# A transformer block on eight cores: identity and mask made on GpSimd, key weights loaded first, other loads moved, zeros in the waits, narrow stacks on 128 rows

## The chip, the cores and the metric

The kernel runs on all eight cores of one Trainium2 chip, each with two of the sixteen batches and no exchange between them. The metric is the device time of the slowest core, in microseconds, as the median over runs.

## What is computed

```python
# x, ctx: (16, 256, 256); D=256, 16 heads of 16; 8 experts, top 2
def mha(xq, xk, xv, Wq, bq, Wk, bk, Wv, bv, Wo, bo, causal):
    q = einsum('bsd,hde->bhse', xq, Wq) + bq;  k = ... ;  v = ...
    scores = einsum('bhqe,bhke->bhqk', q, k) / sqrt(16)      # causal: upper triangle masked
    return einsum('bhqk,bhke->bhqe', softmax(scores), v) @ Wo + bo
n = layernorm(x)
h = mha(n, n, n, ..., causal=True)                # layer A
x = x + mha(h, ctx, ctx, ..., causal=False)       # layer B
f = layernorm(x)
s = f @ W_gate + b_gate                           # two best of eight, their values are the weights
x = x + sum_e w_e * (relu(f @ W1[e] + b1[e]) @ W2[e] + b2[e])
```

## The kernel before

Each core holds two batches (q = 0, 1) of 256 tokens. All products are made in full fp32 precision by splitting each operand into a high part (fp32r, the copy is made on ScalarE) and a low part (the difference, made on VectorE or GpSimd) and multiplying high by high, high by low and low by high. So a product of 256x256 by 256 (`product`, L878) is 12 matmuls, a half (`half_product`, L886) is 6.

Attention. For each batch and layer there is a unit (0, 1: layer A; 2, 3: layer B). A score S(g) of one head is two matmuls (L1042), and VectorE takes its row maxima (L706 and L709 with the causal mask from `cst`, L702 without). After eight heads the job `mt` transposes the maxima into a row which ScalarE stores as a further row of the stacked queries by a DMA (L551). Then the score is made again, transposed and shifted by its maximum, T(n) (L1055), ScalarE takes the exponential (L544), for layer A GpSimd sets the masked half to zero (`affine_select`, L513), and four heads at a time are multiplied by the values (`values`, L1076; the values carry columns of ones for the denominator). `hd` and `ot` transpose heads back and forth (L997, L1003). The stacked queries and keys (`stack_q`, `stack_k`) are written by DMAs from staging tiles, six for a unit's keys (L365), three for its queries (L389, the first ones from ScalarE's queue, L563).

The order is written out by hand, in places called ticks (-19 to 102). Tables say at which tick what runs: `S_START` and `T_START` for the scores, `VALUES_AT` for the value groups (group 0 to 7 is layer A), `JOBS_AT` for all other products on TensorE (`xt` transposes the normalised x, `k1`, `q1`, `v1` first keys, queries, values, `k2`, `v2` those of the context, `fold` and `foldb` fold Wo1 into Wq2, `q2` the second queries, `wo` the output, `w1`, `w2` the experts, `gate`, `gt`, `wt`, `bw` the gate and the experts' second biases), `SPLITS_AT` for ScalarE's weight splits (the low part follows a tick later, on GpSimd if in `POOL_SPLITS`), `LOADS_AT` for the weight pairs that SP loads. Every engine walks through the ticks in order, with its own part of each, and waits for semaphores in that order. An engine that waits at one tick does nothing of a later one. A job named in `LATE` is evacuated from PSUM a tick later. `WARM_UP` and `WARM_AFTER` are products of zeros of 512 columns (L868), on TensorE at the start and behind the ticks named.

Three banks of PSUM serve the jobs, in turn (five after the last score); a bank is free when its last job is evacuated. Weight buffers: two pairs lie early in `prob`, then two places take turns (`raw_own`, `sums`), so SP's loads from the fifth pair on wait until the pair two before is split (L332 to L334).

Places that the argument names:
- L401: both first weights (WQ1, WK1) in one load; L402, L408: identity, then mask and expert numbers loaded; L409, L410: rows (biases along columns) and fold weights loaded at the start.
- L442: root of the variance on GpSimd; L446 to L456: its memsets of the blocks and of `stack_k`; a unit's key DMAs wait for them (`minus_set`, L354).
- L518 to L541: a ScalarE split of a weight waits for its load (L524), and where it overwrites an older weight, for the last product with that one:

```python
for later, name, count in ((WK2, "k1", 2 * B), (WV2, "v1", B), (WO2, "q1", 2 * B)):   # L525
    if WEIGHTS[n] == ("att", later):
        act.wait_ge(done[name], count)
```

- L657 to L662: ScalarE's copy of the context (`CTX_SPLIT`) waits for its load and for the first products of that batch.
- L458 to L469: `split_gate` on GpSimd waits for the gate weights and the second biases.
- L980 and L1016: the gate's transposes over 8 rows, and the bias product over 24 rows.

## Time and profile before

| what | us |
|---|---|
| median of three runs (163.75 to 166.62) | 164.51 |
| the profiled execution | 163.76 |
| its span, on the slowest core (4) | 162.0 |
| spans of the eight cores | 158.8 to 162.0 |
| TensorE busy in the span | 148.4 |
| VectorE, ScalarE, GpSimd busy | 104.9, 93.6, 73.2 |

The profile is one execution, shown for its slowest core; the 1.8 us between its span and its time lie outside the program's instructions. The time of the next kernel is compared with the median. Times in the rows further below are microseconds from the start of the span. Engines: PE is TensorE's products, PEld its weight loads, DVE VectorE, ACT ScalarE, POOL GpSimd, SP the engine that issues most DMAs; "SPq" and "ACTq" are the issues.

### The profile page before, as it was taken

Reading aid. Unit: us, or ns where it says so; the run is one execution under the profiler, and the core shown is the slowest. Engines: PE = TensorE matmul, PEld = TensorE weight load, DVE = VectorE, ACT = ScalarE, POOL = GpSimd, SP = SyncE. Lnnn points to the kernel's source line nnn. Section 1 sums busy time; section 2 is a strip of 40 time slices with the busy share of each in tenths; the row PEclk is TensorE's granted clock in tenths of the full one; section 3 lists DMA queues with packets and bytes.
Section 4 is the critical chain, followed back from the end, with each engine's and each line's share of the span. In section 5 each row is a group of like instructions: output and inputs, shape, how many; then the busy total and the mean of one; then the engine's idle time right before and its main releaser. Section 6 shows DMA issues by size and latency. Waiting matters only on the chain.

```text
span 162.0 us, 3395 instructions; the slowest of 8 cores (158.8 to 162.0 us)
## 1 busy us (share of the span) xinstructions
PE 148.4 (92%) x1220; PEld 128.7 (79%) x1220; DVE 104.9 (65%) x324; ACT 93.6 (58%) x186; POOL 73.2 (45%) x89
## 2 busy tenths in 40 slices
PE   6969869849979999999999999999999999999991
PEld 5759659838758788768868775889999999999990
DVE  5477549948899936998698756315766737542442
ACT  7444433555866978646697668694433544646330
POOL 8778823597896975606000001036333433633500
PEclk9999999995999999999999999999999999999999
DMA  3895979952243635751410000000000000200001
GB/s 100 194 270 161 282 169 298 308 198 49 89 151 116 196 130 192 259 155 52 164 36 0 2 6 2 0 0 4 0 0 4 2 0 0 69 0 0 0 4 65
DMA packets 15324, 15.10 MB, mean 93 GB/s; under 512 B 1771, under 2 KB 14411, under 8 KB 15307
## 3 DMA queue, kind: packets, MB, share of 16 engines
q1 hardware_dynamic: 14795, 14.03, 29.4%
q10 hardware_dynamic: 512, 0.85, 1.6%
q8 instruction: 10, 0.16, 0.5%
q14 instruction: 7, 0.06, 0.1%
HBM read 7.98 MB, written 0.52 MB: 52 GB/s over the span
## 4 chain that ended last, share of the span: by engine, by line
PE 69%; DMA 11%; DVE 7%; SPq 4%; ACT 3%; issue 2%; ACTq 0%; DVEq 0%
PE g_bank L878 22%; PE s_bank L878 11%; PE t_bank L1055 9%; PE s_bank L1042 8%; PE o_bank L1076 8%; DMA prob<-in_ctxT 4%; DMA prob<-in_watt 4%; PE g_bank L886 4%; DMA sums<-in_w 3%; SPq L365 3%; DVE mx L702 2%; PE g_bank L997 2%; SPq L389 1%; PE g_bank L1003 1%; DVE w_down L672 1%
## 5 line engine op out<-in xcount | busy, mean ns | idle before, releaser
L544 ACT ACTIVATE prob<-t_bank 128x384 f32<-128x384 f32 (+1 forms) x64 | 32.8, 543 | 11.0 <-PE t_bank L1055 9.4
L1042 PE MATMUL s_bank<-stack_k,stack_q 128*128 128x256 f32 x128 | 29.6, 317 | 5.1 <-DVE mx L709 3.1
L1042 PEld LDWEIGHTS s_bank<-stack_k,stack_q 128*128 128x128 f32 x128 | 20.2, 195 | 10.8 <-DVE mx L709 3.7
L1055 PE MATMUL t_bank<-stack_q,stack_k 128*128 128x256 f32 x128 | 26.6, 299 | 0.4 <-DMA stack_q<-mrow 0.3
L518 POOL TENSOR_TENSOR staging_q<-raw_own,staging_q 128x512 fp32r<-128x512 f32 x10 | 12.9, 1293 | 23.1 <-ACT staging_q L618 22.9
L702 DVE TENSOR_REDUCE mx<-s_bank 128x2 f32<-128x512 f32 x32 | 20.7, 685 | 2.7 <-PE s_bank L1042 2.5
L1055 PEld LDWEIGHTS t_bank<-stack_q,stack_k 128*128 128x128 f32 x128 | 20.0, 197 | 2.6 <-ACT prob L544 1.6
L878 PE MATMUL g_bank<-act_t,w_up 128*128 128x256 f32 x132 | 17.7, 285 | 0.0
L878 PEld LDWEIGHTS g_bank<-act_t,w_up 128*128 128x128 f32 x132 | 16.5, 191 | 0.7 <-issue 0.4
L513 POOL TENSOR_SCALAR_AFFINE_SELECT prob<-prob 128x256 f32<-128x256 f32 x32 | 13.7, 444 | 4.6 <-ACT prob L544 4.3
L1076 PE MATMUL o_bank<-prob,val 128*32 128x256 f32 (+1 forms) x256 | 15.4, 358 | 0.0
L709 DVE CUSTOM_DVE_ANT_0 s_bank<-s_bank,cst 128x256 f32<-128x256 f32 x32 | 14.8, 463 | 0.0
L442 POOL TENSOR_TENSOR rstd<-rstd,power 128x2 f32<-128x2 f32 x4 | 2.8, 699 | 25.9 <-DVE rstd L684 25.9
L793 DVE SCALAR_TENSOR_TENSOR sums<-g_bank,wexp,sums 128x256 f32<-128x256 f32 x20 | 8.7, 479 | 8.2 <-PE g_bank L878 8.0
L868 PE MATMUL o_bank<-staging_q 128*128 128x512 f32 x32 | 10.9, 479 | 1.4 <-POOL staging_q L446 1.4
L886 PE MATMUL g_bank<-act_t,w_att 128*128 128x256 f32 x72 | 10.1, 285 | 2.0 <-DVE act_t L731 2.0
L878 PE MATMUL g_bank<-w_down,staging_q 128*128 128x256 f32 x84 | 11.4, 285 | 0.0
L886 PEld LDWEIGHTS g_bank<-act_t,w_att 128*128 128x128 f32 x72 | 9.1, 190 | 2.8 <-DVE w_att L672 1.7
L518 POOL TENSOR_TENSOR o_t<-x_in,o_t 128x512 fp32r<-128x512 f32 x5 | 6.4, 1290 | 10.4 <-ACT o_t L618 10.4
L613 ACT ACTIVATE raw_own<-g_bank,bias 128x256 f32<-128x256 f32 x14 | 5.9, 471 | 8.5 <-PE g_bank L878 7.1
L706 DVE CUSTOM_DVE_ANT_0 s_bank<-s_bank,cst 128x128 f32<-128x128 f32 x32 | 9.6, 301 | 1.5 <-PE s_bank L1042 1.1
L878 PEld LDWEIGHTS g_bank<-w_down,staging_q 128*128 128x128 f32 x84 | 10.6, 192 | 0.0
(152 smaller groups left out, 285.4 us busy)
## 6 DMA issues: line engine op xcount, KB each, us to landing
stack_k<-w_down SPq DMA_DIRECT2D x24, 128.0 KB, 2.7
sums<-in_w SPq DMA_DIRECT2D x4, 512.0 KB, 4.5
raw_own<-in_w SPq DMA_DIRECT2D x4, 512.0 KB, 4.0
prob<-in_watt SPq DMA_DIRECT2D x3, 512.0 KB, 6.5
stack_q<-staging_q SPq DMA_DIRECT2D x12, 128.0 KB, 2.1
stack_q<-staging_q ACTq DMA_DIRECT2D x3, 256.0 KB, 4.4
stack_q<-staging_q SPq DMA_DIRECT2D x3, 256.0 KB, 3.4
x_in<-in_x SPq DMA_DIRECT2D x2, 256.0 KB, 4.3
```

Of the source, the lines that this page charges most:

```text
L513: nc.gpsimd.affine_select(out=diagonal, in_=diagonal, compare_op=ALU.is_ge, fill=0.0, base=0, pattern=[[0, 2], [1, P]], channel_multiplier ...
L518: nc.gpsimd.tensor_tensor(hid[number % HIDDEN][:, LO], relu[number % HIDDEN][:], hid[number % HIDDEN][:, HI], ALU.subtract).then_inc(hid_l ...
L544: nc.scalar.activation(prob[:, h % HALF, low:], t_bank[n % 2][:, low:], ACT.Exp, scale=HD ** -0.5) \
L702: nc.vector.tensor_reduce(mx[q][:, :, col:col + 1], s[:, :].rearrange("p (c k) -> p c k", c=2), AX.X, ALU.max).then_inc(max_done, 1)
L706: nc.vector.tensor_tensor_reduce(out=s[:, 0:P], in0=s[:, 0:P], in1=cst[:, CAUSAL + P:CAUSAL + 2 * P], scale=1.0, scalar=-3e38, op0=ALU.add ...
L709: nc.vector.tensor_tensor_reduce(out=s[:, S:2 * S], in0=s[:, S:2 * S], in1=cst[:, CAUSAL:CAUSAL + 2 * P], scale=1.0, scalar=-3e38, op0=ALU ...
L868: nc.tensor.matmul(o_bank[:], zeros[:, 0:P], zeros, start=True, stop=True)
L878: last = nc.tensor.matmul(g[:, o * D:(o + 1) * D], still[:, a, c, o * P:(o + 1) * P], moving[:, b, c, :], start=(c == 0 and a == b), stop= ...
L886: last = nc.tensor.matmul(g[:, 0:S], weights[:, a, c, o * P:(o + 1) * P], data[:, b, c, :], start=(c == 0 and a == b), stop=(c == C2 - 1 a ...
L1042: return nc.tensor.matmul(s_bank[g % 2][:, c * S:(c + 1) * S], stack_q[q][:, at(h), c * P:(c + 1) * P], stack_k[q][:, at(h), h % 2, :], st ...
L1055: return nc.tensor.matmul(t_bank[n % 2][:, col:col + S], stack_k[u % B][:, at(h), h % 2, c * P:(c + 1) * P], stack_q[u % B][:, at(h), :], ...
L1076: last = nc.tensor.matmul(o_bank[32 * i:32 * i + 32, lo:base + S], val[q][:, c, h, :], src, start=(c == 0), stop=(c == 1), skip_group_chec ...
```

## The change

At the start the identity and the causal mask are no longer loaded but made on GpSimd, only the expert numbers are loaded. WK1 is loaded alone and first, WQ1 behind it with a semaphore of its own; the order of the two is swapped in `WEIGHTS` too. The rows for the first values are loaded alone; the other two rows come with the gate weights at tick 8, the fold weights at tick 11 into `res2`. `fold` and `foldb` move from tick -3 to 23 and 20. Five more weights have their low part made on GpSimd. Other jobs, value groups, splits and loads have new ticks, and there are fewer zero products at the start and more behind it. The stacks of the bias product and the transposed gate take all 128 rows, padded with zeros.

The diff, cut to its core (the waits and names that follow from it are left out):

```diff
@@ -74,27 +74,27 @@
 
 
 
-S_START = (0, 9, 17, 25, 43, 53, 63, 71)
-T_START = (13, 22, 30, 41, 58, 66, 75, 84)
+S_START = (0, 9, 17, 27, 43, 53, 63, 71)
+T_START = (13, 22, 30, 41, 57, 65, 75, 84)
 BOTH_HALVES = (0, 1)
-WARM_UP = 20
-WARM_AFTER = {-19: 6, 3: 1, 4: 1, 5: 1, 6: 1, 7: 1, 8: 1}
+WARM_UP = 14
+WARM_AFTER = {-19: 8, -4: 1, -3: 4, -2: 8, -1: 5, 0: 1, 2: 2, 3: 1, 4: 2, 5: 3, 6: 2, 7: 1, 8: 1, 10: 1, 11: 3, 13: 1, 15: 1, 16: 3, 17: 1, 18: 1}
 S_AT = {start + i: 8 * m + i for m, start in enumerate(S_START) for i in range(HALF)}
 T_AT = {start + i: 8 * m + i for m, start in enumerate(T_START) for i in range(HALF)}
 
 
 
 JOBS_AT = {
-    -19: [("xt", 0)], -5: [("k1", 0)], -4: [("k1", 1)],
-    -3: [("q1", 0), ("q1", 1), ("xt", 1), ("foldb", 0), ("fold", 0)], -1: [("k1", 2), ("k1", 3)],
-    1: [("v1", 0)], 3: [("q1", 2)], 4: [("q1", 3)], 6: [("v1", 1)],
-    9: [("mt", 0)], 10: [("k2", 0)], 11: [("k2", 1)], 17: [("mt", 1)], 25: [("mt", 2)], 27: [("hd", 0)],
-    29: [("ot", 0)], 32: [("hd", 1)], 34: [("mt", 3), ("ot", 1), ("k2", 2)], 35: [("q2", 0)],
-    37: [("k2", 3), ("q2", 1)], 40: [("v2", 0)], 46: [("hd", 2)], 49: [("ot", 2)], 54: [("mt", 4), ("hd", 3)],
-    56: [("ot", 3)], 58: [("q2", 2)], 60: [("q2", 3)], 61: [("v2", 1), ("mt", 5)], 70: [("hd", 4)], 72: [("mt", 6)],
-    73: [("ot", 4)], 76: [("hd", 5)], 78: [("ot", 5)], 80: [("mt", 7), ("wo", 0)], 87: [("ht", 0), ("hd", 6)],
-    90: [("w1", 0), ("ot", 6)], 91: [("gate", 0), ("w1", 1)],
-    92: [("w1", 2), ("gt", 0), ("w2", 0), ("w1", 3), ("w2", 1), ("w1", 4), ("hd", 7), ("w2", 2), ("ot", 7), ("w2", 3)],
+    -19: [("xt", 0)], -7: [("k1", 0)], -6: [("k1", 1)], -4: [("q1", 0), ("q1", 1)],
+    -2: [("xt", 1)], -1: [("k1", 2), ("k1", 3)], 1: [("v1", 0)], 2: [("q1", 2)], 3: [("q1", 3)], 7: [("v1", 1)],
+    8: [("mt", 0)], 9: [("k2", 0), ("k2", 1)], 17: [("mt", 1)], 20: [("foldb", 0)], 23: [("fold", 0)],
+    25: [("mt", 2)], 27: [("hd", 0)], 29: [("ot", 0)], 32: [("hd", 1)], 33: [("ot", 1)], 35: [("q2", 0), ("mt", 3)],
+    36: [("v2", 0)], 40: [("k2", 2), ("k2", 3)], 41: [("q2", 1)], 47: [("hd", 2)], 49: [("ot", 2)], 53: [("mt", 4)],
+    54: [("hd", 3)], 56: [("ot", 3)], 58: [("q2", 2)], 60: [("q2", 3)], 61: [("v2", 1), ("mt", 5)], 70: [("hd", 4)],
+    71: [("mt", 6)], 73: [("ot", 4)], 76: [("hd", 5)], 78: [("ot", 5)], 80: [("mt", 7), ("wo", 0)],
+    87: [("hd", 6), ("ht", 0)], 90: [("w1", 0), ("ot", 6)], 91: [("gate", 0), ("w1", 1)],
+    92: [("w1", 2), ("gt", 0), ("w2", 0), ("w1", 3), ("w2", 1), ("w1", 4), ("hd", 7), ("w2", 2), ("ot", 7),
+         ("w2", 3)],
     93: [("w1", 5), ("wt", 0), ("wo", 1)], 95: [("bw", 0)], 96: [("w1", 6)],
     97: [("w2", 4), ("w2", 5), ("ht", 1), ("w1", 7), ("w2", 6), ("gate", 1), ("w1", 8), ("gt", 1), ("w2", 7),
          ("w1", 9), ("w1", 10), ("w2", 8), ("w1", 11), ("wt", 1), ("w2", 9)],
@@ -105,34 +105,35 @@
 JOBS = [(t, name, number) for t in sorted(JOBS_AT) for name, number in JOBS_AT[t]]
 
 VALUES_AT = {
-    21: [0], 24: [1], 29: [2], 30: [3], 35: [4], 42: [5], 48: [6], 52: [7], 62: [8], 68: [9], 73: [10], 74: [11],
-    83: [12], 85: [13], 88: [14], 92: [15],
+    21: [0], 25: [1], 28: [2], 30: [3], 37: [4], 43: [5], 49: [6], 51: [7], 62: [8], 68: [9], 72: [10], 74: [11],
+    82: [12], 85: [13], 89: [14], 92: [15],
 }
 
 
-WEIGHTS = [("att", n) for n in (WQ1, WK1, WV1, WK2, WV2, WO2)] + [(m, e) for e in range(E) for m in ("up", "down")]
+WEIGHTS = [("att", n) for n in (WK1, WQ1, WV1, WK2, WV2, WO2)] + [(m, e) for e in range(E) for m in ("up", "down")]
 ATT_PAIRS = 3
-EARLY_SPLITS = 2
-POOL_SPLITS = {3, 5, 6, 7, 8, 9, 10, 13, 15, 17, 18, 19}
+EARLY_SPLITS = 1
+POOL_SPLITS = {2, 3, 4, 5, 6, 7, 8, 9, 10, 11, 13, 14, 15, 16, 17, 18, 19}
 LOWS_LATER = 1
 SPLITS_AT = {
-    -3: [2], 2: [3], 8: [4, 5], 9: [6], 12: [7], 15: [8], 18: [9], 20: [10], 21: [11], 27: [12], 29: [13], 32: [14],
-    34: [15], 38: [16, 17], 54: [18], 56: [19], 59: [20], 67: [21],
+    -19: [1], -5: [2], -1: [3], 4: [4, 5], 9: [6, 7], 14: [8], 16: [9], 19: [10], 20: [11], 27: [12], 29: [13],
+    31: [14], 36: [15], 38: [16], 39: [17], 50: [18], 59: [19, 20], 67: [21],
 }
-LOADS_AT = {5: [3], 12: [4], 17: [5], 21: [6], 25: [7], 35: [8], 38: [9], 54: [10]}
-
-LN1_STATS, LN1_NORM = -5, -3
+LOADS_AT = {-3: [2], 4: [3], 8: [4], 14: [5], 20: [6], 22: [7], 25: [8], 48: [9], 55: [10]}
+
+LN1_STATS, LN1_NORM = -8, -5
 CTX_SPLIT = (3, 7)
-CTX_LOAD, GATE_SPLIT, B2_REST = -2, 10, 13
-FOLDED_BIAS = 15
-KEYS_FILL = (35, 56)
-RESIDUAL = (25, 30)
+ROWS_LOAD, FOLD_LOAD = -17, 11
+CTX_LOAD, GATE_LOAD = -3, 8
+GATE_SPLIT, B2_REST = 9, 17
+FOLDED_BIAS = 25
+KEYS_FILL = (33, 53)
+RESIDUAL = (23, 31)
 LN2_VAR, LN2_NORM = (84, 96), (85, 97)
 
 LATE = {
-    ("bw", 0), ("bw", 1), ("hd", 1), ("hd", 4), ("k1", 0), ("k1", 1), ("k1", 3), ("k2", 0), ("k2", 1), ("k2", 2),
-    ("ot", 2), ("ot", 6), ("ot", 7), ("q1", 2), ("q1", 3), ("q2", 1), ("q2", 3), ("v1", 0), ("v2", 0), ("v2", 1),
-    ("w2", 9), ("w2", 13), ("wo", 0), ("wo", 1),
+    ("bw", 0), ("bw", 1), ("fold", 0), ("hd", 4), ("k1", 0), ("k1", 1), ("mt", 0), ("mt", 1), ("mt", 2), ("mt", 3),
+    ("mt", 4), ("ot", 2), ("q1", 1), ("q1", 2), ("q1", 3), ("v1", 0), ("v2", 0), ("w2", 9), ("w2", 13), ("wo", 1),
 }
 FREE_TICK = max(S_AT) + 1
 TICKS = range(min(JOBS_AT), max(JOBS_AT) + 2)
...
@@ -193,8 +194,8 @@
         bias = sb("bias", [P, NBCOL], F32)
         q_bias = sb("q_bias", [P, 2, 2], F32)
         rows = sb("rows", [P, 3, D], F32)
-        b2_stack = sb("b2_stack", [3 * E, D], F32R)
-        wexp_stack = sb("wexp_stack", [3 * E, S], F32R)
+        b2_stack = sb("b2_stack", [P, D], F32R)
+        wexp_stack = sb("wexp_stack", [P, S], F32R)
         wexp_parts = [sb(f"wexp_parts{q}", [P, 2, 3 * E], F32R) for q in range(B)]
         cst = sb("cst", [P, NCONST], F32)
 
...
-        fold_raw = prob[:, B:B + 2, :].rearrange("p w (c n) -> p w c n", c=C2)
+        fold_raw = res2
         heads = sb("heads", [P, 4, S], F32)
         o_tok = sb("o_tok", [P, 2, S], F32)
...
@@ -341,8 +345,10 @@
                 sp.dma_start(ctx_raw, ctxT.rearrange("q (c p) s -> p q c s", p=P)).then_inc(ctx_loaded, DMA_INC)
 
             def load_fold():
-                sp.dma_start(fold_raw, watt[WO1T:WQO + 1].rearrange("w (c p) n -> p w c n", p=P)) \
-                    .then_inc(fold_in, DMA_INC)
+                sp.wait_ge(done["xt"], B)
+                for w in range(2):
+                    sp.dma_start(fold_raw[w][:], watt[WO1T + w].rearrange("(c p) n -> p c n", p=P)) \
+                        .then_inc(fold_in, DMA_INC)
...
@@ -398,16 +404,14 @@
                 sp.dma_start(out[q].rearrange("(t p) d -> p t d", p=P), acc[q]).then_inc(out_stored, DMA_INC)
 
             load_x(0)
-            load_weights(0)
-            sp.dma_start(cst[:, 0:P], const[:, 0:P]).then_inc(ident_in, DMA_INC)
+            sp.dma_start(raw_pair(0)[:, WK1], watt[WK1].rearrange("(c p) n -> p c n", p=P)).then_inc(w_in[0], DMA_INC)
             sp.dma_start(bias[:], bcol).then_inc(bias_in, DMA_INC)
+            sp.dma_start(raw_pair(0)[:, WQ1], watt[WQ1].rearrange("(c p) n -> p c n", p=P)).then_inc(queries_in, DMA_INC)
             sp.dma_start(q_bias[:, 0, :], bcol[:, BQ1:BQ1 + 2].rearrange("(w g) c -> g w c", w=PAIRS)) \
                 .then_inc(q_bias_in, DMA_INC)
             load_x(1)
+            sp.dma_start(cst[:, EXPERTS:NCONST], const[:, EXPERTS:NCONST]).then_inc(const_in, DMA_INC)
             load_weights(1)
-            sp.dma_start(cst[:, P:NCONST], const[:, P:NCONST]).then_inc(const_in, DMA_INC)
-            sp.dma_start(rows[:], brow.partition_broadcast(P)).then_inc(rows_in, DMA_INC)
-            load_fold()
             for tick in TICKS:
                 for _, name, number in jobs_at(tick - 1):
                     if name == "k1" and number % 2:
@@ -424,10 +428,15 @@
                             .then_inc(q_bias_in, DMA_INC)
                 if B2_REST == tick:
                     b2_rest()
+                if ROWS_LOAD == tick:
+                    sp.dma_start(rows[:, 0], brow[0].partition_broadcast(P)).then_inc(v_row_in, DMA_INC)
+                if FOLD_LOAD == tick:
+                    load_fold()
                 if CTX_LOAD == tick:
                     load_ctx()
-                    load_weights(2)
+                if GATE_LOAD == tick:
                     load_gate()
+                    sp.dma_start(rows[:, 1:3], brow[1:3].partition_broadcast(P)).then_inc(rows_in, DMA_INC)
                 for j in LOADS_AT.get(tick, ()):
                     load_weights(j)
...
@@ -462,10 +471,14 @@
                 nc.gpsimd.tensor_copy(wg_sb[:, HI], wg_raw[:]).then_inc(wg_split, 1)
                 pool.wait_ge(wg_split, 2)
                 nc.gpsimd.tensor_tensor(wg_sb[:, LO], wg_raw[:], wg_sb[:, HI], ALU.subtract).then_inc(wg_split, 1)
+                nc.gpsimd.memset(wexp_stack[:].bitcast(F32), 0.0).then_inc(padded, 1)
+                nc.gpsimd.memset(b2_stack[:].bitcast(F32), 0.0).then_inc(padded, 1)
                 pool.wait_ge(b2_in, DMA_INC)
-                nc.gpsimd.tensor_copy(b2_stack[:], heads[0:3 * E, 0, :]).then_inc(b2_split, 1)
+                pool.wait_ge(padded, 2)
+                nc.gpsimd.tensor_copy(b2_stack[0:3 * E, :], heads[0:3 * E, 0, :]).then_inc(b2_split, 1)
                 pool.wait_ge(b2_split, 1)
-                nc.gpsimd.tensor_tensor(heads[0:3 * E, 1, :], heads[0:3 * E, 0, :], b2_stack[:], ALU.subtract) \
+                nc.gpsimd.tensor_tensor(heads[0:3 * E, 1, :], heads[0:3 * E, 0, :], b2_stack[0:3 * E, :],
+                                        ALU.subtract) \
                     .then_inc(b2_split, 1)
 
             def residual(q):
@@ -477,13 +490,22 @@
 
             set_blocks()
             nc.gpsimd.memset(power[:], ROOT).then_inc(power_set, 1)
+            nc.gpsimd.memset(cst[:, IDENT:IDENT + P], 1.0).then_inc(ident_set, 1)
+            pool.wait_ge(ident_set, 1)
+            nc.gpsimd.affine_select(out=cst[:, IDENT:IDENT + P], in_=cst[:, IDENT:IDENT + P], compare_op=ALU.is_equal,
+                                    fill=0.0, base=0, pattern=[[1, P]], channel_multiplier=-1).then_inc(ident_set, 1)
+            nc.gpsimd.memset(cst[:, CAUSAL:CAUSAL + 2 * P], 0.0).then_inc(mask_set, 1)
+            pool.wait_ge(mask_set, 1)
+            nc.gpsimd.affine_select(out=cst[:, CAUSAL + P:CAUSAL + 2 * P], in_=cst[:, CAUSAL + P:CAUSAL + 2 * P],
+                                    compare_op=ALU.is_ge, fill=MASKED, base=0, pattern=[[-1, P]],
+                                    channel_multiplier=1).then_inc(mask_set, 1)
             set_zero(0, 0)
-            nc.gpsimd.memset(val[0][:], 1.0).then_inc(val_set[0], 1)
             root(ln1, 0)
             set_minus(0, 0)
             set_zero(0, 1)
             set_minus(0, 1)
             root(ln1, 1)
+            nc.gpsimd.memset(val[0][:], 1.0).then_inc(val_set[0], 1)
             set_minus(1, 0)
             set_minus(1, 1)
...
         def _(act):
             def weight_high(n):
-                act.wait_ge(w_in[n // 2], DMA_INC)
+                if WEIGHTS[n] == ("att", WQ1):
+                    act.wait_ge(queries_in, DMA_INC)
+                else:
+                    act.wait_ge(w_in[n // 2], DMA_INC)
                 for later, name, count in ((WK2, "k1", 2 * B), (WV2, "v1", B), (WO2, "q1", 2 * B)):
                     if WEIGHTS[n] == ("att", later):
...
                 elif n == 0:
                     act.wait_ge(ctx_split, B)
-                    act.wait_ge(done["foldb"], 1)
                 low = P if m // 2 < B else 0
                 nc.scalar.activation(prob[:, h % HALF, low:], t_bank[n % 2][:, low:], ACT.Exp, scale=HD ** -0.5) \
...
-                    nc.scalar.activation(gate_t, psum[0:E, 0:S], ACT.Identity, bias=bias[0:E, BG:BG + 1]) \
+                    nc.scalar.activation(gate_t, psum[:, 0:S], ACT.Identity, bias=bias[:, BG:BG + 1]) \
                         .then_inc(read[name], 1)
                 elif name == "mt":
                     if number >= 2:
                         act.wait_ge(mrow_in[number % 2], DMA_INC * (number // 2))
+                    elif number == 1:
+                        act.wait_ge(padded, 1)
...
@@ -942,17 +971,17 @@
                     last = product(g, w_att[:, ATT_PLACE[WV2]], act_t[number], False)
                 elif name == "fold":
 
-                    pe.wait_ge(fold_in, DMA_INC)
+                    pe.wait_ge(fold_in, 2 * DMA_INC)
                     for o in range(C2):
                         for c in range(C2):
-                            last = nc.tensor.matmul(g[:, o * D:(o + 1) * D], fold_raw[:, 0, c, o * P:(o + 1) * P],
-                                                    fold_raw[:, 1, c, :], start=(c == 0), stop=(c == C2 - 1))
+                            last = nc.tensor.matmul(g[:, o * D:(o + 1) * D], fold_raw[0][:, c, o * P:(o + 1) * P],
+                                                    fold_raw[1][:, c, :], start=(c == 0), stop=(c == C2 - 1))
...
-                                                cst[0:E, IDENT:IDENT + E], start=True, stop=True)
+                                                cst[:, IDENT:IDENT + E], start=True, stop=True)
                 elif name == "w1":
                     if number < E:
                         weights_split(pe, weight("up", number))
...
```

## Rows read from the trace of the kernel before

**Rows 1.** The page's slices of the span, 40 of 4.05 us, in tenths.

```profile
PE   6969869849979999999999999999999999999991
...
PEclk9999999995999999999999999999999999999999
```

**Rows 2.** The chain that ended last: start us, us, what.

```profile
1.31 6.54 DMA prob<-in_watt
...
18.68 7.28 DMA prob<-in_ctxT
...
29.61 4.67 DMA sums<-in_w
...
39.57 0.43 PE s_bank L1042 x2
...
54.26 0.24 PE s_bank L1042 x2
```

**Rows 3.** Timeline 0 to 22 us: start, us, engine, line, what [idle before].

```profile
1.38 7.04 PE L868 MATMUL o_bank<-staging_q 128*128 128x512 f32 x20 [1.38 <-POOL staging_q L446]
...
5.08 0.69 POOL L442 TENSOR_TENSOR rstd<-rstd,power 128x2 f32<-128x2 f32 x1 [1.09 <-DVE rstd L684]
...
5.81 0.88 DVE L689 SCALAR_TENSOR_TENSOR res<-x_in,mv,rstd 128x256 f32<-128x256 f32 x2 [0.88 <-POOL rstd L442]
...
9.45 1.80 POOL L451 MEMSET stack_k<- 64x2048 f32 x1
...
11.55 3.11 PE L886 MATMUL g_bank<-act_t,w_att 128*128 128x256 f32 x24 [1.31 <-DVE act_t L731]
...
13.82 4.82 SPq L365 DMA_DIRECT2D stack_k<-w_down  x6
...
15.27 1.01 PE L955 MATMUL g_bank<-bias,prob 128*128 128x1 f32 x8
...
16.14 1.97 PE L948 MATMUL g_bank<-prob 128*128 128x256 f32 x8
...
21.75 0.50 PE L1042 MATMUL s_bank<-stack_k,stack_q 128*128 128x256 f32 x2 [1.25 <-DMA stack_k<-w_down]
```

**Rows 4.** Timeline 34 to 48 us, columns as in rows 3.

```profile
34.30 0.63 ACT L533 ACTIVATE w_up<-sums 128x512 fp32r<-128x512 f32 x1 [2.67 <-DMA sums<-in_w]
...
35.00 1.27 POOL L506 TENSOR_TENSOR w_up<-sums,w_up 128x512 fp32r<-128x512 f32 x1
...
36.51 0.51 PE L1042 MATMUL s_bank<-stack_k,stack_q 128*128 128x256 f32 x2 [1.98 <-DVE mx L709]
...
37.48 0.97 POOL L513 TENSOR_SCALAR_AFFINE_SELECT prob<-prob 128x256 f32<-128x256 f32 x2
...
44.96 1.74 DVE L672 TENSOR_TENSOR w_down<-sums,w_down 128x512 fp32r<-128x512 f32 x1
...
47.50 0.47 PE L1042 MATMUL s_bank<-stack_k,stack_q 128*128 128x256 f32 x2 [0.81 <-DVE mx L709]
```

**Rows 5.** The page's costliest groups: busy us, mean ns; idle before.

```profile
L513 POOL TENSOR_SCALAR_AFFINE_SELECT prob<-prob 128x256 f32<-128x256 f32 x32 | 13.7, 444 | 4.6 <-ACT prob L544 4.3
```

**Rows 6.** Timeline 47 to 80 us of VectorE and of TensorE.

```profile
64.40 2.58 DVE L702 TENSOR_REDUCE mx<-s_bank 128x2 f32<-128x512 f32 x4 [0.75 <-PE s_bank L1042]
...
69.48 0.86 PE L1076 MATMUL o_bank<-prob,val 128*32 128x256 f32 x16
```

**Rows 7.** The chain again, in the experts' stretch.

```profile
110.47 0.54 PE g_bank L980 x4
...
111.00 3.06 PE s_bank L878 x24
...
123.56 0.43 PE s_bank L1016 x2
...
123.99 4.51 PE g_bank L878 x36
```

**Rows 8.** The page's DMA issues: KB each, us from issue to landing.

```profile
wg_raw<-in_wg SPq DMA_DIRECT2D x1, 8.0 KB, 7.8
```

28 lines of the change are left out of this document (17 added, 11 removed).

## The prediction

> **What bounds the kernel now.** I read the slices of the span first, then the chain of waits, then the timeline of the stretches in which the chain leaves TensorE. The slices [rows 1] show TensorE nearly full from the eleventh slice (40 us) on, with holes before it, and one slice (36 to 40 us) at the lower clock. The chain [rows 2] says the same: behind 43 us it runs almost only through TensorE; ahead of it, it passes three loads: the first weights (landed at 7.85), the context (25.96) and the first expert's weights (34.28). So the time is: when the dense stretch begins, plus TensorE's work in it, plus a fixed tail. A change pays if it starts the dense stretch earlier or takes products out of it; what it puts into it is paid in full.
>
> The sum is made against this execution: span 162.0 us, 1.8 us outside the span, 163.76 in all. That is 0.75 below the median of the three runs, 164.51.
>
> **The start.** Before, key weights wait behind query weights: one 512 KB load for both, then the query split on ScalarE and VectorE, and the first key product starts at 11.55 [rows 3]. Now the key weights come alone in 256 KB. Half the bytes land no earlier than half the pair's 6.54 us (4.6) and no later than the pair (7.85) [rows 2]; I take 5.8, a little below the middle, since only x is ahead of them; at 7.85 the low part would be ready at 9.2, which is no later than the first key product below. The 14 zero products in place of 20 end at 6.3 to 6.9 by the row of the 20, and the normalised x is ready at 5.81 + 0.88 = 6.69. So the transposes start at 6.8 instead of behind the 20 zeros, at 8.3; product, copy and low part of x take some 1.9 (as 11.55 less 8.3 and less the 1.35 of the query split on ScalarE and VectorE that stood between), so 8.7. The 8 zeros behind the transposes hold TensorE to about 9.2; then the first key product starts: 2.35 earlier. The identity and mask on GpSimd are four operations of 768 elements per partition together, where a memset of 2048 takes 1.80: 0.7, with their waits about 1 us. They lie in the 1.09 us that GpSimd waited for the variance, at 5.08 [rows 3], and in the time of a memset of val that moves behind the second root. That cover is just enough; without it the keys' memsets move by up to 1 us.
>
> The key copies (SP, six issues) then start when both key halves are evacuated (11.1) and when GpSimd has set the minus rows, 9.45 + 1.80 = 11.25 [rows 3]: 11.3 instead of 13.82. From there to the first score it took 7.9 us; SP's six issues (4.82) are most of it and stay. First score at 19.3 instead of 21.75: **-2.4**. If GpSimd's lane slips by its 1 us it is -1.4; nothing sees it earlier than -2.5, because the minus rows bind.
>
> SP has 133 + 64 KB of constants, 256 KB of rows and 512 KB of fold weights less ahead of the context, but issues it behind the key copies still: issue at 16.1 instead of 18.68, landing 7.28 later at 23.4. It moves with the first score and is no further gain.
>
> **From the first score to the dense stretch.** Before, ScalarE stands until 34.30 for the first expert's weights, the evacuation of the second keys behind it; VectorE waits for that, row maxima stop, and TensorE waits 1.98 us at 36.51 [rows 4]. The diff puts those evacuations ahead of the split. But it also puts the split of WV2 at tick 4, and that split waits (line 525) until both first value products are done, the second of which is now at tick 7. Behind it on ScalarE stand the context split, the first maxima row and the second keys. Up to its end TensorE has eight score pairs (0.24 each [rows 2]), a value product of 12 (1.44), two query halves (1.44) and 11 zeros (2.4, by 0.22 at full clock, twice a 256-column product), then the second value product (1.44): 8.6 us, 27.9. Two splits, a context split, the maxima's copy and its DMA issue give 31.1 for the second keys, and VectorE is released at 32.5. So one stall takes the place of another: the score of 36.51 comes at about 34.5, **-2.0** in place of the -2.4, not in addition. Seven more zeros stand here; they lie in the waits for row maxima, and if not, they cost at most 0.35 each by the row of the 20 [rows 3], 2.4.
>
> **Clock.** From 38 to 40 us a pair of score products took 0.43, later 0.24 [rows 2], and the slice shows the lower granted clock [rows 1]. More zeros stand ahead of that stretch now, and TensorE is busier there. Five pairs at 0.19 are 0.95; VectorE's maxima would bind a part, so **-0.8** (bounds 0 and -1.0).
>
> **Splits moved to GpSimd.** The split that held VectorE for 1.74 us at 44.96, beside a GpSimd operation [rows 4], is gone from VectorE; TensorE waited 0.81 for its maxima at 47.50 [rows 4]: **-0.8** (bounds 0 and -1.7).
>
> **Fold.** Its 16 instructions took 15.27 to 18.11 [rows 3], in a stretch where TensorE waited. At ticks 20 and 23 they lie in the dense stretch: **+2.6** (2.84 less the last product's drain; nothing hides it).
>
> **GpSimd's lane.** Five more weight splits are its work now. It starts two of them and the second context part at 28.6, when ScalarE is past tick 7: three operations of 1.28 [rows 4], 32.4. The gate split with its two paddings I put at two such operations, 2.6 (its parts have 24 rows or 32 columns, but four waits): 35.0, just where the split behind it started before [rows 4]. From there it has 11 splits of 1.28, 32 selects (13.7 together [rows 5]) and four residual sums at half a split: 30.4, to 65.4. The last value product of layer A, which needs them all, started at 69.48 [rows 6]; I expect it at 67 to 68, so the lane just fits. Inside it, the third group (tick 28) needs 6 splits, 12 selects and one residual: 35.0 + 7.7 + 5.2 + 1.3 = 49.2, while TensorE, by the products of ticks 14 to 27 from 34.5 on, would be there near 48.6: **+0.6** (bounds 0 and 2.5).
>
> **Layer B's scores.** In the diff the first score of layer B stands ahead of the sixth value group instead of behind it; VectorE needs 0.64 per score [rows 6] and is the limit for some 16 of them, so it gains about the group's 0.8 and a little from the shifted ticks: **-1.0** (bounds 0 and -1.5).
>
> **128 rows.** The 24-row pair cost 0.43 where a full-row pair costs 0.24, and the 36 products behind it 4.51 instead of 4.32; the 8-row gate transposes 0.54, and the 24 products behind 3.06 instead of 2.88 [rows 7], at 0.12 per full-row product [rows 2]. With full rows: 2 x (0.19 + 0.19), and for the gate transposes 2 x (0.54 - 0.44 + 0.18) with 0.11 per instruction from the bias fold [rows 3]: **-1.3** (bounds 0 and -1.3). That all lies in the dense end.
>
> The Trainium skill, page TensorE: Matmul & The Clock Gate, section Why this matters for your kernels, says that a single product over 32 rows takes as long as one over 128; by it the term would be 0 and the sum 1.3 higher, and here the rows say otherwise.
>
> Sum: -2.0 - 0.8 - 0.8 + 2.6 + 0.6 - 1.0 - 1.3 = -2.7: 161.1 for this execution, 161.8 from the median. I forecast **161.4**, between the two.
>
> **Rivals.**
> A wider gain: the stall on ScalarE is shorter than I walked it (the value products come sooner, row maxima run on). Then the old stall's 1.98 comes in beside the start's full 2.4, 4.4 in place of the 2.0 in the sum: 161.4 - 2.4 = **159.0**. For it: the old stall ended with a load (34.30 [rows 4]), and the new one hangs on no load, so whatever quickens TensorE quickens it too. Against: the wait of line 525, and what stands behind it on ScalarE.
> The start's gain is lost: context and expert weights arrive as late as before, because the 16 engines are shared; then the -2.0 goes to about 0 and the rest stays: 161.4 + 2.0 = **163.4**. For it: the context took 7.28 us for 512 KB where the expert's pair took 4.67 [rows 2]. Against: less is loaded ahead of them.
> The widening does nothing, as by a product's cost that depends on its columns alone: 161.4 + 1.3 = **162.7**. Against: the 0.19 stands on both sides of every narrow group in rows 7.
> The other side, GpSimd's lane decides. The gate weights are issued at about 27.2 instead of 20.4, behind 512 KB; they took 7.8 to land [rows 8], which is 35.0 instead of the 32 I use, and the lane then ends its gate split at 37.6. Splits 6 and 7, the load of the fifth weight pair that waits for their buffer, ScalarE's split of that pair and the exponentials behind it all move by 2.6; selects at 0.49, as the first two ran [rows 4], in place of 0.43 add 1.9: 161.4 + 4.5 = **165.9**. It makes the kernel slower from a gate split that ends past 38. For it: the lane has no slack in my walk. Against: the 4.67 of a 512 KB load that has the queue alone [rows 2].
>
> **Chances.** They are read from how firmly rows bear each case. Forecast 0.43 (160.2 to 162.6), wider gain 0.26, gain lost 0.17, widening void 0.05, GpSimd 0.09. Faster by over 2% (about what a measurement can tell) means under 161.2: the wider gain and 0.18 of the forecast, 0.44. Slower by over 2% is past 167.8: 0.04, a part of the GpSimd case. Within: 0.52. The range for 8 in 10 is 158.2 to 165.0.
>
> **What will show it.** First key product at 9.2, first score at 19.3; VectorE idle behind ScalarE near 30 to 32.5; granted clock full from 30 to 45; the gate split's end on GpSimd (35 right, 38 wrong); a wait of TensorE for selects near the third group; the bias product pair at 0.24 and no 0.19 behind it; the last masked group at 67 to 68. I am wrong if the first score comes after 20.5, if ScalarE isn't held near 28, or if the selects end past 68.

## The result and the profile after

The changed kernel takes 167.07 us (median of 6, 166.68 to 168.21) where the kernel before takes 164.49 (6, 163.75 to 166.62) beside it: ratio 1.0164, 95% interval [1.0133, 1.0195]. The forecast was 161.4, with 165.0 as its upper end.

The profiled execution has a span of 164.9 us on its slowest core; the cores lie between 161.9 and 164.9 (mean 164.0), where before they lay between 158.8 and 162.0 (mean 160.0). First the slices of the page, 40 of 4.12 us, beside [rows 1]:

```profile
PE   6889899968999899898999999999999899999990
PEclk9999999978999999999999999999999999999999
```

TensorE is fuller up to 37 us (slices 1 to 9), as meant, and the stretch of lower clock is still there. The timeline of core 1 from the first score to the first exponent (start, us, engine, line, what [idle before]; the first lines answer to [rows 3], the others to the early part of [rows 4]):

```profile
19.85 0.47 PE L1071 MATMUL s_bank<-stack_k,stack_q 128*128 128x256 f32 x2
...
29.33 1.16 ACT L558 ACTIVATE w_att<-raw_own 128x512 fp32r<-128x512 f32 x2 [3.82 <-PE g_bank L907]
29.67 0.42 SPq L439 DMA_DIRECT2D rows<-in_brow  x1
...
31.30 0.96 ACTq L575 DMA_DIRECT2D stack_q<-mrow  x1
32.37 0.84 ACT L662 ACTIVATE w_down<-g_bank,bias 128x256 fp32r<-128x256 f32 x2 [1.10 <-PE g_bank L915]
32.88 0.87 DVE L826 SCALAR_TENSOR_TENSOR w_down<-g_bank,bias,w_down 128x256 fp32r<-128x256 f32 x2 [1.96 <-ACT w_down L662]
33.08 1.01 SPq L350 DMA_DIRECT2D res<-in_watt  x2
...
34.45 1.24 PE L1071 MATMUL s_bank<-stack_k,stack_q 128*128 128x256 f32 x4 [1.46 <-DVE mx L735]
35.49 0.63 PE L1084 MATMUL t_bank<-stack_q,stack_k 128*128 128x256 f32 x2
```

T0, the first transposed score (the L1084 row), is where it goes wrong. As a mean over the eight cores' timelines, the first score moved from 20.98 to 20.14, the first maxima product mt(0) from 30.07 to 29.54, but T0 from 32.87 to 35.73. ScalarE stands 3.82 us at the split of WV2, the second keys' eviction comes at 32.37 behind it, VectorE has waited 1.96 for that, and TensorE 1.46 for VectorE. That last wait is 1.45 to 1.59 us on all eight cores. From T0 to the end it is 127.1 us before and 128.2 after (mean span less T0). These 4.0 us between the mean spans are more than the usual loss, since the profiled execution of the kernel before is its shortest of six: over all executions the mean span is some 161.1 us before and 164.1 after. Followed to the end, as means over the cores:

| start of | before | after | difference |
|---|---|---|---|
| the first score | 20.98 | 20.14 | -0.8 |
| T0 | 32.87 | 35.73 | +2.9 |
| T16, the first transposed score of the second unit | 50.36 | 53.19 | +2.8 |
| T63, the last transposed score | 103.19 | 107.62 | +4.4 |
| the last product | 156.50 | 160.26 | +3.8 |

So 2.9 us are lost ahead of T0, another 1.6 between T16 and T63, and 0.7 come back in the experts' stretch. The traces of the runs with the later split, the fold's load ahead, the splits back on VectorE and the start alone are of executions slower than the others of their kernels, so times read from these may be somewhat long.

The chain that ended last, in three stretches (start us, us, what), beside [rows 2] and [rows 7]:

```profile
30.04 2.56 POOL w_att L528 x2
...
32.66 6.90 DMA raw_own<-in_w
...
39.59 0.63 ACT w_up L558
...
43.41 0.79 PE g_bank L984 x8
...
46.47 1.73 PE g_bank L977 x8
...
113.75 0.34 PE g_bank L1009 x4
114.09 2.96 PE s_bank L907 x24
...
126.59 0.70 DVE res L798
...
129.84 1.60 DVE x_in L715
...
131.57 0.63 PE s_bank L922 x4
```

The load of the second expert's weights now goes at 32.66, behind GpSimd's two low parts, and lands 6.9 us later; the fold's two products stand in the dense stretch; near 127 us layer norm 2 of the second batch is the last to arrive.

That load, as the chain and the timelines show it, is what carries the delay on from T0. As a mean over the cores it is issued 0.55 us later than before (32.90 against 32.35) and lands 3.06 later (39.09 against 36.03): beside the loads put behind it takes 6.2 us instead of 3.7. ScalarE then waits for it at its split, on all eight cores, 0.49 to 1.87 us, with the exponents queued behind; before, on none. Before, core 4:

```profile
33.11 0.37 SPq L335 DMA_DIRECT2D raw_own<-in_w  x1
...
39.14 0.62 ACT L533 ACTIVATE w_up<-raw_own 128x512 fp32r<-128x512 f32 x1
```

After, core 1 and then core 5:

```profile
39.59 0.63 ACT L558 ACTIVATE w_up<-raw_own 128x512 fp32r<-128x512 f32 x1 [1.66 <-DMA raw_own<-in_w]
```

```profile
37.65 0.63 ACT L558 ACTIVATE w_up<-raw_own 128x512 fp32r<-128x512 f32 x1 [0.61 <-DMA raw_own<-in_w]
```

Core 5 has its T0 at 35.40, like the others, but its weights landed 1.9 us ahead of core 1's. Its T8 comes at 43.66, that of the others at 44.8 to 45.9, and its span is the shortest. On six of the eight cores T8 starts 6.03 to 6.04 us behind that landing, on the other two 6.1 and 6.7.

### The profile page after: what moved, and what is told of

Its sections match the earlier page's. It is cut to its first block, busy times and chain, and to the rows that moved or that the text cites. A ratio compares the mean times of both kernels' runs of the same rounds, so it can differ in the third digit from the quotient of the medians.

```text
span 164.9 us, 3471 instructions; the slowest of 8 cores (161.9 to 164.9 us)
## 1 busy us (share of the span) xinstructions
PE 152.8 (93%) x1252; PEld 133.2 (81%) x1252; DVE 102.8 (62%) x319; ACT 93.6 (57%) x186; POOL 79.5 (48%) x100
## 4 chain that ended last, share of the span: by engine, by line
PE 72%; DVE 9%; DMA 6%; ACT 4%; POOL 3%; issue 2%; ACTq 1%; DVEq 0%; POOLq 0%; SPq 0%
PE g_bank L907 20%; PE s_bank L907 11%; PE s_bank L1071 9%; PE o_bank L1105 9%; PE t_bank L1084 7%; PE g_bank L915 5%; DMA raw_own<-in_w 4%; PE o_bank L897 3%; DVE mx L728 2%; PE g_bank L1026 2%; DMA x_in<-in_x 2%; POOL w_att L528 2%; DVE stats L703 1%; ACTq L587 1%; PE g_bank L977 1%
## 5 line engine op out<-in xcount | busy, mean ns | idle before, releaser
L568 ACT ACTIVATE prob<-t_bank 128x384 f32<-128x384 f32 (+1 forms) x64 | 33.5, 546 | 13.0 <-PE t_bank L1084 10.7
L1071 PEld LDWEIGHTS s_bank<-stack_k,stack_q 128*128 128x128 f32 x128 | 21.1, 196 | 8.8 <-issue 3.0
L1084 PE MATMUL t_bank<-stack_q,stack_k 128*128 128x256 f32 x128 | 26.3, 296 | 0.5 <-ACT prob L568 0.5
L897 PE MATMUL o_bank<-staging_q 128*128 128x512 f32 x64 | 20.4, 435 | 1.4 <-POOL staging_q L455 1.4
L1084 PEld LDWEIGHTS t_bank<-stack_q,stack_k 128*128 128x128 f32 x128 | 19.9, 196 | 2.2 <-ACT prob L568 1.7
L897 PEld LDWEIGHTS o_bank<-staging_q 128*128 128x128 f32 x64 | 12.7, 211 | 3.2 <-POOL staging_q L455 1.4
L535 POOL TENSOR_SCALAR_AFFINE_SELECT prob<-prob 128x256 f32<-128x256 f32 x32 | 12.8, 413 | 5.1 <-ACT prob L568 4.9
L540 POOL TENSOR_TENSOR o_t<-x_in,o_t 128x512 fp32r<-128x512 f32 x5 | 6.5, 1295 | 10.5 <-ACT o_t L644 10.5
L1105 PEld LDWEIGHTS o_bank<-prob,val 128*32 128x32 f32 x256 | 6.7, 109 | 5.3 <-POOL prob L535 0.6
```

Source lines behind the costliest of these rows:

```text
L535: nc.gpsimd.affine_select(out=diagonal, in_=diagonal, compare_op=ALU.is_ge, fill=0.0, base=0, pattern=[[0, 2], [1, P]], channel_multiplier ...
L540: nc.gpsimd.tensor_tensor(hid[number % HIDDEN][:, LO], relu[number % HIDDEN][:], hid[number % HIDDEN][:, HI], ALU.subtract).then_inc(hid_l ...
L568: nc.scalar.activation(prob[:, h % HALF, low:], t_bank[n % 2][:, low:], ACT.Exp, scale=HD ** -0.5) \
L897: nc.tensor.matmul(o_bank[:], zeros[:, 0:P], zeros, start=True, stop=True)
L1071: return nc.tensor.matmul(s_bank[g % 2][:, c * S:(c + 1) * S], stack_q[q][:, at(h), c * P:(c + 1) * P], stack_k[q][:, at(h), h % 2, :], st ...
L1084: return nc.tensor.matmul(t_bank[n % 2][:, col:col + S], stack_k[u % B][:, at(h), h % 2, c * P:(c + 1) * P], stack_q[u % B][:, at(h), :], ...
```

## The experiments

All ratios are to the kernel before, run beside each kernel. Ticks, jobs and splits are named as ahead of the prediction.

### Parts of the change undone

**Zeros.**

```diff
-WARM_AFTER = {..., -1: 5, 0: 1, 2: 2, 3: 1, 4: 2, 5: 3, 6: 2, 7: 1, 8: 1, 10: 1, 11: 3, 13: 1, ...}
+WARM_AFTER = {..., -1: 5, 3: 1, 4: 1, 5: 1, 6: 1, 7: 1, 8: 1}
```

> The changed kernel with the zeros of the waits from tick 0 on put back to those of the kernel before: 6 zeros in place of 25, everything else as changed. Theory A (the zeros lie on TensorE's path between S0 and T0: 19 of 0.23 us, of which those of ticks 0 to 8, some 7, cost about 1.6 us and the rest fill true idle time): 165.4 us, T0 at about 34 in place of 35.5. Theory B (the zeros are hidden in waits, T0 is late because ScalarE stands at the split of WV2): 167 us, T0 still at 35 to 36, TensorE's idle time longer by what the zeros took. Theory C (the zeros hold the clock): 168 to 169 us, with more pairs at 0.43.

168.86 us, 1.0304 [1.0238, 1.0369]: slower still. T0 stays at 35.7 (mean), and TensorE's wait ahead of it, on every core 2.4 to 2.5 us, has grown by what the zeros took:

```profile
34.25 1.14 PE L1071 MATMUL s_bank<-stack_k,stack_q 128*128 128x256 f32 x4 [2.52 <-DVE mx L735]
```

The mean granted clock over cores and runs is 0.984 without them and 0.994 with them. So here B and C hold: in this order the zeros stand in waits and keep the clock up.

**The split of WV2 and WO2 later.**

```diff
-    ..., 4: [4, 5], 9: [6, 7], 14: [8],
+    ..., 9: [4, 5, 6, 7], 14: [8],
```

> The changed kernel with the splits of WV2 and WO2 (numbers 4 and 5) moved from tick 4 to tick 9, where the kernel before has them about. Theory A (zeros): 166.5 to 167 us, the wait of ScalarE for v1(1) gone and TensorE as late as before at T0. Theory B (ScalarE's wait of 3.82 us at this split makes mt(0), the second keys' evictions and so T0 late): 165.0 to 165.5 us, T0 at about 34; the slot of the weights is then free later, the next load lands later, and what that costs shows as a wait for the split behind it.

173.32 us, 1.0446 [1.0377, 1.0516]. T0 is hardly earlier (35.2), though from the first score to T0 it is 1.0 us shorter (14.6 against 15.6) and TensorE's wait for VectorE falls to 0.40 to 0.54. Their buffer comes free later, and the second expert's load is issued at 37.87 on its profiled core instead of 32.66; ScalarE waits 4.4 to 8.4 us for it. The early split is a price paid for that load, and Theory B's gain is not to be had this way.

**Fold and its load back in the start.**

```diff
-    -2: [("xt", 1)], ... 20: [("foldb", 0)], 23: [("fold", 0)],
+    -2: [("xt", 1), ("foldb", 0), ("fold", 0)], ...
```

> The changed kernel with fold and foldb put back into the start (tick -2, in the place of 13 zeros, their load issued behind the first key weights into the score tiles not yet used). Theory D (2.5 us of products moved out of the wait at the start into the dense stretch is the whole loss): 164.5 us, S32 earlier by 2.5. Rival (the load of 0.5 MB is back ahead of the keys' shares, and S0 is later by what it takes): S0 at 21 to 22 and 166 to 167 us.

167.31 us, 1.0175 [1.0129, 1.0221]: no change. The first score comes at 20.20 (mean), so the early load costs the start nothing and the rival falls. Theory D falls too: T0 to the end is 1.4 us shorter, but T0 is at 36.5, because on five cores TensorE now also waits 0.57 to 1.76 us for a transfer, that of the row maxima.

**Places of ticks 6 to 11; then the splits as well.**

```diff
-    7: [("v1", 1)], 8: [("mt", 0)], 9: [("k2", 0), ("k2", 1)],
+    6: [("v1", 1)], 9: [("mt", 0)], 10: [("k2", 0)], 11: [("k2", 1)],
```

> The changed kernel with the job places of ticks 6 to 11 put back: v1(1) at tick 6 in place of 7, mt(0) at 9 in place of 8, the two halves of k2 at 10 and 11 in place of both at 9; everything else as changed. In the changed kernel VectorE stands 1.96 us before the evictions of k2 (32.88) while two scores already written wait behind them, and TensorE stands 1.46 us for a score buffer (34.45). Theory P (these places make T0 late, by about 2.9 us as a mean over the cores): T0 at 33 to 34 and 164.5 to 165.5 us. Rival Q (the split of WV2 at tick 4 holds ScalarE, wherever the jobs are): T0 at 35 to 36 and 167 us. Rival F (the fold's load behind that of the first expert holds the split at tick 14): T0 earlier, but T8 still at 44 to 45 and 166.5 us.

> As the run with the places of ticks 6 to 11 put back, and the splits of WV2 and WO2 at tick 8 (in place of 4) and the first expert's at tick 15 (in place of 14), as in the kernel before. Theory P: no better than the places alone, 164.5 to 165.5 us. Rival Q (the order of the splits on ScalarE is what counts): 2 us better than the places alone.

170.06 us, 1.0286 [1.0233, 1.0339], and with the splits 172.22, 1.0414 [1.0377, 1.045]. With the places alone TensorE's wait for VectorE is gone on all eight cores, as Theory P says, and T0 is at 33.6 on two of them. On the six others T0 now waits for the transfer of the row maxima, 0.32 to 4.29 us; core 7:

```profile
38.92 0.79 PE L1084 MATMUL t_bank<-stack_q,stack_k 128*128 128x256 f32 x2 [4.29 <-DMA stack_q<-mrow]
```

The mean T0 is 35.6, as in the changed kernel. But the transfer isn't the same in both. From its issue to its last packet it takes 2.2 to 6.8 us here and 1.9 to 3.2 in the changed kernel, where it is done 1.0 to 2.3 us ahead of T0. So this second wait wasn't there under the first; it came with a slower transfer. With the splits too, T0 is at 35.2, five cores wait 0.52 to 2.18 us for the transfer, and ScalarE waits 2.8 to 6.7 us for the second expert's weights, loaded at 38.0.

**Fold's load ahead of the expert's.**

```diff
-ROWS_LOAD, FOLD_LOAD = -17, 11
+ROWS_LOAD, FOLD_LOAD = -17, 7
```

> The changed kernel with the load of the fold's two matrices issued at tick 7 in place of 11, so that it goes ahead of the first expert's weights (issued at 32.66, landed at 39.56, ScalarE waiting 1.66 us for them at the split of tick 14) in place of sharing the transfer engines with them. Theory F (that wait sets T8 and what follows): the weights land at about 37.5, T8 1.5 us earlier, 165.5 us. Theory P (T0 is late before that): 167 us, the exponents start no earlier. If the load of WV2's neighbours (issued just ahead) lands later for it, the split at tick 9 waits and it is slower: 168 us.

171.21 us, 1.0351 [1.0296, 1.0406]: the third case by its wait, and 3 us past its time. ScalarE now waits up to 1.47 us at the split of tick 9, on six cores, where the changed kernel has no such wait. T0 is at 37.5 (mean): five cores wait 0.39 to 2.77 us there for the transfer of the row maxima, which the theories left out.

**Splits back on VectorE.**

```diff
-POOL_SPLITS = {2, 3, 4, 5, 6, 7, 8, 9, 10, 11, 13, 14, 15, 16, 17, 18, 19}
+POOL_SPLITS = {3, 5, 6, 7, 8, 9, 10, 13, 15, 17, 18, 19}
```

> The changed kernel with the five splits moved to GpSimd (2, 4, 11, 14, 16) back on VectorE. Theory G (GpSimd's lane is what makes the loads late: the low parts of WV2 and WO2 take 2.56 us there, and the load of the first expert can only go behind them): that load is issued 1.3 us earlier, at 31.6, the split of tick 14 starts at 37.8 in place of 39.1, and 165.5 us. Rival D (transfers share the engines, so that it lands as late as before): 167 us. Rival V (VectorE, which is behind at S12, gets 0.7 us of work more there): 167.5 us.

172.99 us, 1.0455 [1.0397, 1.0514]. The load is issued 0.75 us earlier (mean), but VectorE stands at WV2's low part, with the row maxima queued behind it:

```profile
30.09 0.69 DVE L698 TENSOR_TENSOR w_att<-raw_own,w_att 128x512 fp32r<-128x512 f32 x1 [2.76 <-ACT w_att L558]
```

TensorE waits 2.65 us for that ahead of mt(0), on every core, and at T0 (40.1) another 0.91 to 3.59 for the transfer of the row maxima. Rival V had the direction and missed the size: a low part follows its high part, so moving the split to tick 4 needs the move to GpSimd.

**Places, and all loads early.** The places as above, the fold in the start, and

```diff
-CTX_LOAD, GATE_LOAD = -3, 8
+CTX_LOAD, GATE_LOAD = -3, -2
```

> The changed kernel with the places of ticks 6 to 11 put back, the loads of rows and gate at tick -2 in place of 8 and the fold's load and products back in the start. With the places alone TensorE waited 0 to 4.3 us at T0 for the transfer of the row maxima, 8 KB issued at 31.0 to 31.9 that landed up to 7 us later. Theory D (the loads put behind share the engines with that transfer): the wait is gone, T0 at 33.5 and 165 us. Rival (the first expert's load alone delays it): the wait stays, T0 at 35 and 167 to 168 us.

167.25 us, 1.0172 [1.0137, 1.0208]. TensorE waits for the maxima's transfer on no core; T0 is at 33.8 to 34.3; core 5:

```profile
34.05 0.40 PE L1083 MATMUL t_bank<-stack_q,stack_k 128*128 128x256 f32 x2
```

Theory D's mechanism is borne out, its time isn't. The second expert's weights land at 36.1, and nothing waits for them. Yet of the 1.7 us regained at T0, 0.9 are lost behind it (T0 to the end 129.1 us against 128.2), and the 0.9 that is left in the mean span (163.2 against 164.1 over all executions) doesn't show on the slowest core (165.5 against 165.4). Why T0 to the end is 2.3 us longer here than in the run with the fold back (126.8) is open.

### Parts alone on the kernel before

**128 rows.** The stacks are padded to 128 rows, as in the change.

> The kernel before with one part of the change alone: the stacks of the narrow products padded to 128 rows. If the product is as long on 24 rows as on 128: 164.5 us, ratio 1.000. If the narrow pair costs what its rows show (0.43 in place of 0.24 for each of 16 bias pairs less the time behind them): 163.2 us, ratio 0.992.

164.65 us, 1.0031 [0.9999, 1.0064]. The pair does go from 0.43 to 0.24, and from T63 to the last product it is 52.65 us instead of 53.32, yet the time doesn't move. A new wait of TensorE for layer norm 2 of the second batch takes part of it, 0.46 us here as in the changed kernel (its core 1):

```profile
131.57 0.63 PE L922 MATMUL s_bank<-cst,x_in 128*128 128x128 f32 x4 [0.46 <-DVE x_in L715]
```

For the rest, the mean span over all executions is 160.6 us against 160.9, and the time outside the span is longer, 2.3 to 2.8 us in nine of ten executions, where the kernel before has 1.7 to 1.8 in nearly all. Why is open.

**Places and early split.**

```diff
-    6: [("v1", 1)], 9: [("mt", 0)], 10: [("k2", 0)], 11: [("k2", 1)], ... 8: [4, 5],
+    7: [("v1", 1)], 8: [("mt", 0)], 9: [("k2", 0), ("k2", 1)], ... 4: [4, 5],
```

> The kernel before with this part of the change alone: v1(1) at tick 7, mt(0) at 8, both halves of k2 at 9, and the splits of WV2 and WO2 at tick 4. Theory P: T0 about 2 us later than in the kernel before (mean over the cores 32.9), 166 to 167 us. If the places cost only together with the zeros between them: 164.5 us, no difference.

169.3 us, 1.0267 [1.023, 1.0303], with T0 7.8 us later (40.7). This prices more than the places. In the kernel before, q1(3) is at tick 4, so its eviction stands on ScalarE behind the split that waits for v1(1); VectorE waits 3.64 us for it, and then TensorE:

```profile
32.30 0.48 DVE L799 SCALAR_TENSOR_TENSOR staging_q<-g_bank,q_bias,staging_q 128x256 fp32r<-128x256 f32 x1 [3.64 <-ACT staging_q L636]
```

```profile
35.21 0.58 PE L1022 MATMUL g_bank<-cst,mx 128*8 128x128 f32 x2 [4.33 <-DVE mx L709]
```

The change avoids this by having q1(2) and q1(3) one tick earlier; a split that waits costs what is queued behind it.

**Loads behind.** Gate, b2 and two bias rows, at tick 8:

```diff
-            sp.dma_start(rows[:], brow.partition_broadcast(P)).then_inc(rows_in, DMA_INC)
+            sp.dma_start(rows[:, 0], brow[0].partition_broadcast(P)).then_inc(v_row_in, DMA_INC)
...
-                    load_gate()
+                if tick == 8:
+                    load_gate()
+                    sp.dma_start(rows[:, 1:3], brow[1:3].partition_broadcast(P)).then_inc(rows_in, DMA_INC)
```

> The kernel before with one part alone: the loads of the gate, of b2 and of the last two bias rows (256 KB spread to 128 partitions) issued at tick 8, as in the change, in place of in the start. Theory D (loads put behind collide with the maxima's transfer and with the first expert's weights): T0 0.5 to 1.5 us later against the first score than the 11.9 us of the kernel before, 165 to 166 us. If the loads put behind cost nothing there and help the start: 164 us.

167.68 us, 1.0198 [1.0138, 1.0258]. This one part, which the forecast priced at nothing, costs 3.3 us, no less than the whole change. The first score isn't earlier (21.1), and T0 waits on all eight cores, 1.87 to 6.00 us, for 8 KB of row maxima. The chain of core 1:

```profile
31.07 8.04 DMA stack_q<-mrow
...
39.16 0.80 PE t_bank L1058 x2
```

The load of the bias rows is issued on SP at 31.04, beside it:

```profile
31.04 0.42 SPq L432 DMA_DIRECT2D rows<-in_brow  x1
```

In the kernel before, on core 0, the same transfer is issued at 30.26 and T0 starts at 32.18 without a wait for it. From its issue to its last packet it took 1.4 to 2.0 us on the eight cores there, and 3.6 to 7.6 here. The Trainium skill, page DMA: Bandwidth & Descriptors, section Issuing engines are not separate DMA queues, says that a transfer issued by another engine still goes through the same transfer engines; the rows agree, since ScalarE issued the 8 KB and SP the rest. The large loads are late too: ScalarE waits 3.4 us (mean) for the first expert's weights instead of 1.8, the second expert's land at 40.0 instead of 36.0, and T16 is at 53.8 instead of 50.4. From T16 to T63 it is 52.9 us, as in the kernel before.

### The start alone, and parts added to it

**Start.** Everything from tick 0 on as before, the fold and the loads of rows and gate in the start; what stays of the change is the start and the 128 rows.

> The changed kernel with everything from tick 0 on put back to the kernel before (places, zeros, splits, loads, evictions, starts of the stages), and fold and foldb back in the start at tick -2, the loads of rows and gate at tick -2: what is left of the change is its start (identity and mask made on GpSimd, WK1 first, layer norm 1 earlier) and the 128 rows. If the start's gain (the first score 0.84 us earlier as a mean over the cores, 20.14 in place of 20.98) is carried to the end: T0 at about 32.1, 163.7 us. If it is lost because transfers decide when ScalarE gets its weights: T0 at 32.9 and 164.5 us.

163.38 us, 0.9927 [0.9894, 0.9959]: faster than both kernels, in the time of the first case. Its T0 of 32.1 didn't come: it is 33.2 in the trace of this run and 32.5 to 33.0 in four more traces with the same start, against 32.9 before. The gain is small and stands on the slowest core (span 161.7 against 162.8), hardly in the mean (160.7 against 161.0). The other parts are added to this one.

```diff
# zeros
-WARM_AFTER = {-19: 8, -4: 1, -3: 4, -1: 2, 3: 1, 4: 1, 5: 1, 6: 1, 7: 1, 8: 1}
+WARM_AFTER = {-19: 8, -4: 1, -3: 4, -1: 2, 0: 1, 2: 2, 3: 1, 4: 2, 5: 3, 6: 2, 7: 1, 8: 1, 10: 1, ...}
# layer B (with its jobs, values, evictions and splits)
-S_START = (0, 9, 17, 25, ...); T_START = (..., 58, 66, ...); LOADS_AT = {..., 25: [7], 35: [8], ...}
+S_START = (0, 9, 17, 27, ...); T_START = (..., 57, 65, ...); LOADS_AT = {..., 23: [7], 25: [8], ...}
# fold
-    -2: [("xt", 1), ("foldb", 0), ("fold", 0)],
+    -2: [("xt", 1)], ... 20: [("foldb", 0)], 23: [("fold", 0)],
# splits on GpSimd
-POOL_SPLITS = {2, 3, 5, 6, 7, 8, 9, 10, 13, 15, 17, 18, 19}
+POOL_SPLITS = {2, 3, 4, 5, 6, 7, 8, 9, 10, 11, 13, 14, 15, 16, 17, 18, 19}
```

> The kernel that keeps only the start of the change and its 128 rows (163.4 us), with the 25 zeros of the change from tick 0 on in place of 6. If the zeros lie on TensorE's path: the stretch from the first score to mt(0) grows from 9.2 us by 1 us or more, 164.4 us. If what they cost is given back by the clock: 163.4 us, the mean granted clock above 0.986.

165.28 us, 1.0022 [1.0001, 1.0044]: 0.95% above the start, 1.6 us. From first score to mt(0) it is 10.3 us, where the kernel with the splits added has 9.2; the clock is 0.995, and doesn't give it back. Here the zeros are on the path.

> The kernel that keeps only the start of the change and its 128 rows (163.4 us), with the order of the change from tick 24 on: layer B's scores and exponents, its jobs, values, evictions, splits and loads. If this order costs what is left of the loss (2.2 us as a mean span over the cores, when waits for the maxima's transfer are gone): 165.6 us, and layer B's first score later by that. If not: 163.4 us.

166.35 us, 1.009 [1.0056, 1.0124]: 2.7 us above the start. SP's queue shows one thing that comes late. In the changed kernel (its core 1):

```profile
56.04 0.37 SPq L339 DMA_DIRECT2D raw_own<-in_w  x1
56.53 3.91 SPq L371 DMA_DIRECT2D stack_k<-w_down  x6
60.71 8.16 SPq L395 DMA_DIRECT2D stack_q<-staging_q  x6
```

A load that waits for a split on GpSimd stands ahead of layer B's key copies. In this run, too, they go at 56.41, behind that load:

```profile
55.94 0.37 SPq L339 DMA_DIRECT2D raw_own<-in_w  x1
56.41 3.89 SPq L370 DMA_DIRECT2D stack_k<-w_down  x6
```

With the old order, in the run with the splits alone, they go ahead of it:

```profile
50.72 3.90 SPq L371 DMA_DIRECT2D stack_k<-w_down  x6
54.75 0.52 SPq L340 DMA_DIRECT2D raw_own<-in_w  x1
```

That the copies go 5.7 us later is shown; that it is the price isn't, since layer B's first score comes at 63.65 (mean), where the start alone has 63.6 and the run with the splits 63.3. From T16 to T63 it is 54.4 us with the new order, where the start alone has 53.0; all traces with the new order have 54.1 to 54.5. That is about half of the 2.7. Where the rest lies the trace doesn't show, and the edit moves scores, jobs, values, splits and loads together, so which of them costs it isn't known.

> The kernel that keeps only the start of the change and its 128 rows (163.4 us), with the fold as in the change: loaded behind the first expert's weights and computed at ticks 20 and 23 in place of the start. If its 2.5 us of products are paid whole in the dense stretch and its load takes nothing from others: 165.9 us, the start no shorter. If its load delays the first expert's weights as well: 166.5 us or more, with ScalarE waiting at their split.

166.75 us, 1.0106 [1.0077, 1.0135]: 2.9 us above the start, nearer the second case. T0 waits for the maxima's transfer on all eight cores, 0.40 to 1.92 us, and comes 0.8 us later than in the run with the splits; from T0 to the end it is 130.95 us against 128.1. The run moves the load too (to tick 13, where the change has 11) and puts eleven zeros into the start in place of the fold, and ScalarE waits 3.9 to 5.3 us for the first expert's weights, so not all of the 2.9 is the products.

> The kernel that keeps only the start of the change and its 128 rows (163.4 us), with four more low parts on GpSimd (weights 4, 11, 14 and 16), as in the change. If GpSimd's lane holds the load of the first expert: that load issued 0.7 us later (32.8) and 164 to 164.5 us. If VectorE is the one that gains: 162.6 us.

163.88 us, 0.9931 [0.9869, 0.9993]: no difference from the start. No gain of VectorE's relief is seen; the interval is about a microsecond to either side and doesn't rule out the 0.8 that was forecast.

**Two more.** The bias rows' load at tick 26 instead of -2, and the start without the 128 rows:

> The kernel that keeps only the start of the change and its 128 rows (0.993 of the kernel before), with the load of the last two bias rows (256 KB) moved from tick -2 to tick 26, behind the load of the fourth expert, where the transfer engines are half idle and nothing needs it until the values of layer B. If that load holds up the first keys or the maxima's transfer where it is: T0 0.5 us earlier, 162.8 us. If it is hidden where it is: no difference, 163.4 us.

> The kernel that keeps only the start of the change, without the 128 rows: the stacks of the narrow products are read on 24 and 8 rows again. If the 128 rows give nothing by themselves (alone on the kernel before they gave 1.003): 163.4 us, as with them. If they are worth the 0.64 us by which the chain of the last stage became shorter in their own run: 164.0 us.

168.21 us, 1.0197 [1.0144, 1.0251], and 164.22 us, 0.9979 [0.9955, 1.0002]. The first was ill laid out: GpSimd's residual sum reads a bias row at tick 25, so it stood some 6 us on its profiled core (46.95 to 53.20), with the selects behind it, and TensorE waited 4.62 for those. For its question the trace has an answer all the same: T0 is at 32.94, no earlier than the 32.84 of the second run. The second says that without the rows the start can't be told from no change, and that the rows are worth about 0.5% beside it (the two intervals just touch), though on the kernel before alone no gain was seen.

## Why the prediction was wrong

- **The start** came as walked (first score 19.3, here 19.85), but was sized against the wrong row. The profiled core before had its first score at 21.75 [rows 3]; the eight cores had it between 19.8 and 22.1, and now all have it between 19.8 and 20.4. As a mean that is 0.84, not 2.4, and nearer 0.6 over all traces: 21.0 to 21.2 in the four with the old start, 20.1 to 20.7 in the sixteen with the new.
- **From the first score to the dense stretch** is the step that failed: -2.0 forecast, +2.9 measured at T0 and +2.8 at T16. The stall itself was there, ScalarE held at WV2's split and then the second keys and VectorE, each 0.4 to 1.4 us later than walked. Two things were missing. "One stall takes the place of another" was taken to end the matter, but the maxima still owed behind it hold TensorE once more at 34.45. And "the new one hangs on no load" left out that a load hangs on it: the split also holds GpSimd's two low parts (30.04 to 32.6), and the second expert's load goes behind them. That load then takes 6.2 us, and ScalarE waits for it on all eight cores, as shown above.
- **The loads put behind** had no price at all. "No further gain" was said of the start's side, which the runs bear out; on the other side, put behind on the kernel before, they delay the 8 KB that T0 waits for and both experts' weights, +2.0% alone. In the changed kernel the 8 KB are in time for T0; there it is the second expert's weights that come late.
- **Zeros** were "in the waits", with 2.4 as their price if not. Both were seen: hidden where VectorE is late anyway, 1.6 us where it isn't. The seven more were counted only up to the second value product; up to T0 there are eleven more (17 against 6), and 19 in all.
- **Clock**, -0.8: on the profiled core the lower clock stayed; pairs of scores ran at 0.43 from 35.5 to 38.5 us. Over all executions the mean granted clock rose, from 0.987 to 0.990 before to 0.994, but no gain of time is seen.
- **Splits moved**, -0.8: no gain seen when added to the start. Their use is to let the early split stand.
- **Fold**, +2.6: 2.9 when added, with a wait at T0 and a later load in it. The size fits; the run doesn't part the products from these.
- **GpSimd's lane**, +0.6: its gate split ended at 36.4 (35.0 walked), the third group didn't wait and the fourth waited 0.36 for a select. The masked groups end at 73.0, not at 67 to 68, and the selects at 72.5. That is one of the prediction's own signs of being wrong, but a sign of late exponents, since TensorE doesn't wait for GpSimd there. The rival in which GpSimd decides didn't come with its gate split at 38; its path did, one weight pair earlier: low parts on GpSimd, the load behind them, ScalarE's split of it, the exponents.
- **Layer B's scores**, -1.0: wrong sign, +1.6 from T16 to T63 in the change and +2.7 when added. The gain was counted on VectorE; SP's queue, where a load was moved ahead of the keys, was not followed. Whether that is the cause stays open.
- **128 rows**, -1.3: the pairs fell as forecast (0.34 and 0.24, and 2.96 behind the gate transposes, against [rows 7]). From the first gate transposes to the last product it is 47.41 us, 0.67 less than before (113.75 to 161.16, against 110.47 to 158.55). Most of the other half is taken back where layer norm 2 of the second batch now arrives last (126.59 to 131.57, the chain above): TensorE waits 0.46 us for it, and in the kernel before not at all. The rule of the Trainium skill that was weighed there (page TensorE: Matmul & The Clock Gate, section Why this matters for your kernels), that 32 rows take as long as 128, doesn't fit these pairs: 0.43 against 0.24.

The single prices don't add up to the change: zeros 1.6, layer B 2.7, fold 2.9 and, on the kernel before, the loads 3.3 us make 10.5, while the change as a whole stands 3.9 us above its own start (1.0164 less 0.9927, of 164.5). The parts wait in the same places at the same time, and as far as the traces show, undoing one part brought out or made another wait, so no undoing helped. How the 2.9 us at T0 divide is known only in part. Without VectorE's stall the mean T0 is the same (35.6), as the transfer took longer in that run; without both waits it is 34.1, of which the zeros make about 1. I estimate that T0 of the changed kernel would have come some 1.2 us earlier (mean) without VectorE's stall: that wait is 1.45 to 1.59 us, and the last packet of the maxima lands 1.0 to 2.3 us ahead of T0, which starts 0.3 to 0.5 behind it in the runs where it waits for it. What the rest of the loss hangs on, T0 to T16 on the second expert's weights and T16 to T63 on layer B's order, is read from the traces and from parts added one at a time; no run takes the loss away from the whole change.

## What to carry to other kernels

Price every load that is moved later by the smallest transfer that the next stage waits for and by the next weights in the queue, and follow the queue that it is put into, not only the one that it leaves. A part that seems free in a packed schedule is best tested by adding it to the smallest version that gains, because undoing it in the full change may only bring out another wait. Read the start of a stage on all cores before a gain is sized from the slowest one, and follow a delay to the end: the stage in which it first shows need not be the one that carries it on.

## What the hardware showed that was not expected

- A transfer of 8 KB took 1.4 to 2.0 us, from its issue to its last packet, in the kernel before and 3.6 to 7.6 when the loads put behind were issued just ahead of it (the run with that part alone, all cores). From 32 to 36 us the transfer engines of its core 1 were busier than in the kernel before (share 0.94 against 0.53) and moved less (127 against 185 GB/s).
- Zeros raised the mean granted clock by some 0.01 in both orders (0.984 to 0.994 in the changed kernel, 0.986 to 0.995 when added to the start). The first kernel was faster with them by about 2 us, the second slower by 1.6: a higher granted clock isn't a shorter time by itself.
